# V from the raw input, normalised loads in a ring, and a levels' loop over pairs of chunks

### What does this kernel compute?

```python
xn = group_norm(x)                     # 32 groups, eps 1e-5
a = abs(xn)                            # per channel over all pixels:
q = floor(255 * (a - a.min()) / (a.max() - a.min()))
FQ, FK = high_pass(fft2(q)), low_pass(fft2(q))
Q, K = Wq @ FQ + bq, Wk @ FK + bk
mask = max(softmax(Q^T K / 16, axis=0)) @ max(Q)   # the softmax is over an axis of length 1
V = Wv @ xn + bv
x = x + V + V * mask
x = x + conv3x3(group_norm(x), weight)  # second layer, untouched
```

### What does the change do?

V is computed from the raw input: `Wv` is scaled in place by `rstd` for each input channel, and a product of the scaled `Wv` with the mean is subtracted from the bias. `xn` keeps the raw input, and normalised loads go into a ring of three 1,536-column slots, which only the extrema read. Levels are then formed from the raw input with scale and bias. 13 chunks of V come before the loop, in three pairs of PSUM banks. The loop works on 1,024 columns at a time, rounds in place, and multiplies one half of a V chunk per pair. The shift for ScalarE's sums comes from 128 columns and is taken after the first aggregate. TensorE gets 2 x 4 products whose result nobody reads, around the second group norm. Hardware loops in this part are written out. The diff, cut to its core:

```diff
-VLEAD = 11
+VLEAD = 13
+VPAIRS = tuple(range(2 * (CHUNKS - 1 - VLEAD)))
+NORM_AFTER = (8, 10, 12, 15, 17, 19)
-        v_first_ps = [psum[:, 2 * c:2 * c + 2] for c in range(LOADW // CHUNK)]
+        v_lead_ps = [psum[:, 2 * c:2 * c + 2] for c in range(VBANKS)]
+        v_loop_ps = [psum[:, b] for b in (4, 5, 2, 3)]
...
             for c in range(LOADS):
-                v = xn[:, 0, c * LOADW:(c + 1) * LOADW]
-                pool.tensor_scalar(v, v, rstd[:, 0, 0:1], nbias[:, 0, 0:1], ALU.mult, ALU.add).then_inc(s_xn[0], 1)
+                if c >= NSLOTS:
+                    pool.wait_ge(s_ext, 2 * (c - NSLOTS + 1))
+                pool.tensor_scalar(normed[:, c % NSLOTS], xn[:, 0, c * LOADW:(c + 1) * LOADW], rstd[:, 0, 0:1], nbias[:, 0, 0:1], ALU.mult, ALU.add).then_inc(s_xn[0], 1)
...
+            def levels(g):
+                if g > 1:
+                    act.wait_ge(s_T, 2 * g - 2)
                 for a in range(HALVES):
+                    act.activation(level[:, g % 2, a], xn[:, a, 2 * g * CHUNK:2 * (g + 1) * CHUNK], ACT.Abs,
+                                   bias=qz[:, 1, a:a + 1], scale=qz[:, 0, a:a + 1]).then_inc(s_level, 1)
...
+            for h in range(2 * VLEAD):
+                v_copy(h // 2, h % 2, v_lead_ps[h // 2 % VBANKS][:, h % 2])
+                if h in NORM_AFTER:
+                    normalise(NORM_AFTER.index(h))
...
+            for g in range(PAIRS):
+                levels(g)
+                v_copy_of_pair(g - 2)
...
+            def transposes(g):
+                if g == 0:
+                    v_of_pair(0)
+                pe.wait_ge(s_quant, 2 * g + 2)
+                for slot in range(2):
+                    c = 2 * g + slot
+                    if g > 0:
+                        pe.wait_ge(s_qT, c - 1)
+                    for t in range(CT):
+                        for a in range(HALVES):
+                            at = slot * CHUNK + t * P
+                            last = pe.transpose(qT_ps[:, slot, t, a * P:(a + 1) * P],
+                                                whole[:, g % 2, a, at:at + P], ident_h[:, :])
+                    last.then_inc(s_T, 1)
+                if g > 0:
+                    sums(2 * g - 2, 0, start=g == 1)
+                    sums(2 * g - 1, 1)
+                    v_of_pair(g)
...
+            def keep_clock(count):
+                for _ in range(count):
+                    pe.matmul(sums_ps[:, 0:2 * P], ident, cst[:, 0:2 * P], start=True, stop=True)
...
+            pe.wait_ge(s_wvr, 1)
+            pe.wait_ge(s_x[0][0], 16)
...
+            keep_clock(4)
             group_sums(1, 1, 2)
+            keep_clock(4)
+            pe.wait_ge(s_wvr, 2)
+            pe.wait_ge(s_x[1][0], 16)
...
+                if layer == 0:
+                    dve.wait_ge(s_wv, 16)
+                    dve.tensor_scalar(wv_sb[:, lo], wv_sb[:, lo], rstd[:, 0, lo:hi], None, ALU.mult).then_inc(s_wvr, 1)
...
+            def sample_shift():
+                dve.wait_ge(s_x[1][0], 16)
+                step(dve.bn_stats(sample[:, :], xn[:, 1, 0:P]))
+                dve.tensor_scalar(shift[:, :], sample[:, 1:2], -1.0, None, ALU.mult).then_inc(s_shift, 1)
...
+            def quantise(g):
                 for a in range(HALVES):
+                    dve.wait_ge(s_level, 2 * g + a + 1)
+                    dve.tensor_scalar(level[:, g % 2, a], level[:, g % 2, a], qz[:, 4, a:a + 1], ROUND,
                                       ALU.add, ALU.add).then_inc(s_quant, 1)
+                if g > 0:
+                    copy_tiles(2 * g - 2)
+                    copy_tiles(2 * g - 1)
...
-            step(load_stats(1, DVE_LOADS[0], 0, 0, 1))
-            dve.tensor_scalar(shift[:, :], stats[:, 1, 0, 1:2], -1.0, None, ALU.mult).then_inc(s_shift, 1)
+            group_norm(0, 0, 0, 1)
             dve.wait_ge(s_shift, 1)
-            group_norm(0, 0, 0, 1)
-            load_stats(1, DVE_LOADS[0], 0, 1)
-            extrema_of(0, 0)
+            load_stats(1, DVE_LOADS[0], 0)
+            extreme(0, 0, 0)
...
             group_norm(0, 1, 1, 2, act_at + len(ACT_LOADS))
+            extreme(0, 0, 1)
```

More of the change, by code:

```diff
@@ L60 @@
 PAIRS = CHUNKS // 2
-VLEAD = 11
-VPAIRS = CHUNKS - 1 - VLEAD
+VLEAD = 13
+VPAIRS = tuple(range(2 * (CHUNKS - 1 - VLEAD)))
+VBANKS = 3
+NSLOTS = 3
+NORM_AFTER = (8, 10, 12, 15, 17, 19)
 GROUPS = 32
@@ L210, in build @@
         scratch = fb("scratch", [P, 5632])
-        level = scratch[:, 0:2048].rearrange("p (s a n) -> p s a n", s=2, a=HALVES)
-        rounded = scratch[:, 2048:4096].rearrange("p (s a n) -> p s a n", s=2, a=HALVES)
-        whole = scratch[:, 2048:4096].bitcast(F16).rearrange("p (s a n w) -> p s a n w", s=2, a=HALVES, w=2)[..., 0]
+        level = scratch[:, 0:4096].rearrange("p (s a n) -> p s a n", s=2, a=HALVES)
+        whole = scratch[:, 0:4096].bitcast(F16).rearrange("p (s a n w) -> p s a n w", s=2, a=HALVES, w=2)[..., 0]
         qT = scratch[:, 4096:5120].bitcast(BF16).rearrange("p (s t c) -> p s t c", s=2, t=CT)
+        normed = scratch[:, 0:NSLOTS * LOADW].rearrange("p (s n) -> p s n", s=NSLOTS)
         wv_sb = scratch[:, 5120:5632].rearrange("p (a o) -> p a o", a=HALVES)
@@ L239, in build @@
         bv_sb = fb("bv_sb", [P, HALVES])
+        bv_centred = fb("bv_centred", [P, HALVES])
         stats = fb("stats", [P, HALVES, RCH, 6])
         shift = fb("shift", [P, 1])
+        sample = fb("sample", [P, 6])
         sums_x = fb("sums_x", [P, 3, len(ACT_LOADS)])
@@ L263, in build @@
         v_ps = psum[:, 4:6]
-        v_first_ps = [psum[:, 2 * c:2 * c + 2] for c in range(LOADW // CHUNK)]
+        v_lead_ps = [psum[:, 2 * c:2 * c + 2] for c in range(VBANKS)]
+        v_loop_ps = [psum[:, b] for b in (4, 5, 2, 3)]
+        v_mean_ps = psum[:, 7, 64:64 + HALVES]
         sums_ps = psum[:, 6]
@@ L286, in build @@
         s_shift, s_sums = sem("shift_ready"), sem("shifted_sums")
+        s_wvr, s_vmean, s_vbias = sem("wv_scaled"), sem("mean_product"), sem("v_bias_ready")
         s_xn = [sem("xn_ready0"), sem("xn_ready1")]
@@ L506, in normalise @@
             def normalise(i):
-                v = xn[:, 1, i * LOADW:(i + 1) * LOADW]
-                act.activation(v, v, ACT.Identity, bias=nbias[:, 0, 1:2], scale=rstd[:, 0, 1:2]).then_inc(s_xn[1], 1)
+                act.wait_ge(s_ext, 2 * (LOADS + i - NSLOTS + 1))
+                act.activation(normed[:, (LOADS + i) % NSLOTS], xn[:, 1, i * LOADW:(i + 1) * LOADW], ACT.Identity, bias=nbias[:, 0, 1:2], scale=rstd[:, 0, 1:2]).then_inc(s_xn[1], 1)
             def shifted_sums():
@@ L516, in shifted_sums, with v_copy @@
                                        func, bias=shift[:, :], accum_out=sums_x[:, k, n:n + 1]).then_inc(s_sums, 1)
-            def levels(c, slot, j, copy=True):
-                if past(c - 1):
-                    act.wait_ge(s_quant, 2 * c - 2)
+            def levels(g):
+                if g > 1:
+                    act.wait_ge(s_T, 2 * g - 2)
                 for a in range(HALVES):
[L522 to L527, removed]
+                    act.activation(level[:, g % 2, a], xn[:, a, 2 * g * CHUNK:2 * (g + 1) * CHUNK], ACT.Abs,
+                                   bias=qz[:, 1, a:a + 1], scale=qz[:, 0, a:a + 1]).then_inc(s_level, 1)
+            def v_copy(c, m, bank):
                 act.wait_ge(s_v, 2 * c + m + 1)
-                act.activation(value[:, m, bass.ds(c * CHUNK, CHUNK)], banks[:, m],
-                               ACT.Identity, bias=bv_sb[:, m:m + 1]).then_inc(s_vout, 1)
+                act.activation(value[:, m, c * CHUNK:(c + 1) * CHUNK], bank,
+                               ACT.Identity, bias=bv_centred[:, m:m + 1]).then_inc(s_vout, 1)
             act.wait_ge(s_cst, 16)
@@ L539, in _, with v_copy_of_pair @@
             act.wait_ge(s_sums, 2 * len(ACT_LOADS))
[L540 to L548, removed]
-            act.wait_ge(s_qz, 2)
-            alternating(act, lambda c, slot, j: levels(c, slot, j, copy=False), 0, 1)
-            alternating(act, levels, 1, VPAIRS + 1)
-            alternating(act, lambda c, slot, j: levels(c, slot, j, copy=False), VPAIRS + 1, PAIRS)
+            act.wait_ge(s_vmean, 1)
+            for m in range(HALVES):
+                act.activation(bv_centred[:, m:m + 1], v_mean_ps[:, m:m + 1], ACT.Identity, scale=-1.0,
+                               bias=bv_sb[:, m:m + 1]).then_inc(s_vbias, 1)
+            act.wait_ge(s_vbias, HALVES)
+            for h in range(2 * VLEAD):
+                v_copy(h // 2, h % 2, v_lead_ps[h // 2 % VBANKS][:, h % 2])
+                if h in NORM_AFTER:
+                    normalise(NORM_AFTER.index(h))
+            act.wait_ge(s_qz, 2)
+            def v_copy_of_pair(g):
+                if g in VPAIRS:
+                    h = VPAIRS.index(g)
+                    v_copy(VLEAD + h // 2, h % 2, v_loop_ps[h % 4])
+            for g in range(PAIRS):
+                levels(g)
+                v_copy_of_pair(g - 2)
+            v_copy_of_pair(PAIRS - 2)
```

(104 more changed lines are left out.)

### Where does the old version spend its time?

The page is one execution under the profiler, slowest core; times in us unless marked ns, Lnnn a source line. Parts: engine busy times, 40 slices in busy tenths (PEclk is TensorE's granted clock), DMA queues, the critical chain, the costliest instruction groups (busy, mean ns, idle before and its releaser), DMA issues.

```text
span 490.9 us, 6824 instructions
## 1 busy us (share of the span) xinstructions
PE 428.7 (87%) x2198; PEld 363.5 (74%) x2198; DVE 377.8 (77%) x626; ACT 219.9 (45%) x320; POOL 115.2 (23%) x148
## 2 busy tenths in 40 slices
PE   0066999998999999996169999999999999999994
PEld 0022444665677777774069999999999999999994
DVE  5689997656368999997879994894895886786760
ACT  1358537764688888886035213312411511421200
POOL 1164000000539988999600000000000000000000
PEclk9997899999999999999569999999999999999999
DMA  8953000114318888888200011002003003003003
GB/s 337 414 220 73 0 0 2 32 32 115 86 27 168 163 164 152 152 162 183 37 0 2 0 77 53 1 9 120 0 0 128 0 0 129 0 0 128 0 0 128
DMA packets 14438, 40.41 MB, mean 82 GB/s; under 512 B 1364, under 2 KB 8151, under 8 KB 14295
## 3 DMA queue, kind: packets, MB, share of 16 engines
q0 software_dynamic: 8400, 15.34, 16.6%
q1 hardware_dynamic: 6022, 24.89, 13.1%
HBM read 30.79 MB, written 9.44 MB: 82 GB/s over the span
## 4 chain that ended last, share of the span: by engine, by line
PE 64%; DVE 11%; ACT 10%; issue 5%; DMA 5%; POOL 2%; SPq 1%; DVEq 1%; ACTq 0%; POOLq 0%
PE psum L849 46%; PE psum L723 11%; DVE scratch L997 3%; DMA xn<-x 3%; ACT scratch L567 2%; ACT psum L558 2%; ACT scratch L561 2%; PE psum L822 2%; PE psum L705 2%; DVE stats L1031 2%; PE psum L716 2%; DMA value<-x 1%; DMA table_ring<-inverse 1%; DVE value L1023 1%; ACT u_w L570 1%
## 5 line engine op out<-in xcount | busy, mean ns | idle before, releaser
L849 PE MATMUL psum<-v_ring,u_w 128*128 128x384 f32 x1260 | 226.5, 342 | 0.0
L849 PEld LDWEIGHTS psum<-v_ring,u_w 128*128 128x128 f32 x1260 | 226.3, 188 | 0.0
L657 ACT ACTIVATE v_ring<-v_buf 128x768 fp32r<-128x768 f32 x35 | 29.6, 847 | 102.1 <-PE psum L849 94.4
L777 PE MATMUL psum<-wq_sb,scratch 128*128 128x256 f32 x288 | 72.8, 383 | 1.3 <-ACT scratch L567 1.3
L777 PEld LDWEIGHTS psum<-wq_sb,scratch 128*128 128x128 f32 x288 | 49.5, 190 | 13.7 <-DVE class_max L1006 1.4
L723 PE MATMUL psum<-xn,scratch 128*128 128x512 f32 (+1 forms) x120 | 56.9, 622 | 2.3 <-ACT value L529 2.3
L1109 DVE TENSOR_TENSOR v_ring<-v_buf,v_ring 128x768 fp32r<-128x768 f32 x35 | 33.4, 954 | 21.2 <-ACT v_ring L657 21.2
L723 PEld LDWEIGHTS psum<-xn,scratch 128*128 128x128 f32 x120 | 22.9, 199 | 27.2 <-issue 27.0
L923 DVE TENSOR_REDUCE ext<-xn (+1 forms) x24 | 40.1, 1744 | 0.9 <-POOL xn L385 0.6
L388 POOL DMA_DIRECT2D table_ring<-inverse x24 | 20.3, 847 | 85.6 <-PE psum L766 85.2
L997 DVE TENSOR_TENSOR scratch<-scratch,psum 128x768 f32<-128x768 f32 x24 | 22.8, 951 | 19.8 <-ACT scratch L561 15.2
(11 more groups left out here) (113 smaller groups left out, 597.7 us busy)
## 6 DMA issues: line engine op xcount, KB each, us to landing
xn<-x SPq DMA_DIRECT2D x12, 768.0 KB, 12.0
out<-value SPq DMA_DIRECT2D x6, 1536.0 KB, 5.2
value<-x POOLq DMA_DIRECT2D x21, 384.0 KB, 5.5
table_ring<-inverse POOLq DMA_DIRECT2D x24, 288.0 KB, 5.4
region_w<-wconv SPq DMA_DIRECT2D x6, 384.0 KB, 3.3
region_w<-forward SPq DMA_DIRECT2D x1, 1728.0 KB, 19.7
scratch<-x SPq DMA_DIRECT2D x3, 384.0 KB, 5.7
scratch<-wvT SPq DMA_DIRECT2D x1, 256.0 KB, 11.4
```

Of the source, the lines that this page charges most:

```text
L657: act.activation(split_part(p, 0), transformed(p), ACT.Copy).then_inc(s_hi, 1)
L777: pe.matmul(query_ps[:, d], fq[:, j, a, d * P:(d + 1) * P], wq_sb[:, a, :], start=a == 0, stop=False)
L849: last = pe.matmul(product(p, m).rearrange("p t w -> p (t w)"), u_w[:, n, p, wl, m * P:(m + 1) * P], v_ring[:, p % VS, vl, :, n // 3, n % ...
```

### How long did it take before?

| | before |
|---|---|
| median of 3 runs | 494.33 us |
| profiled execution, its own time | 492.71 us |
| profiled execution, its span | 490.9 us |
| busy: PE, DVE, ACT, POOL | 428.7, 377.8, 219.9, 115.2 us |
| level scales of half 1 ready (DVE, L936) | 76.9 us |
| first level on ScalarE (L522) | 78.16 us |
| first transposes on TensorE (L705) | 80.06 us |
| last sums of the loop end (L716), copied by DVE (L983) | 118.4 us |
| granted TensorE clock, 20 to 70 us in tens | 1.00, 0.75, 0.84, 0.90, 1.00 |

### Did it help?

New time over old: 0.986, so faster.

| | before | after |
|---|---|---|
| median of all runs | 493.79 us (490.83 to 494.84, 4 runs) | 486.10 us (483.96 to 487.79, 4 runs) |
| ratio to before, 95% interval | | 0.986 [0.9825, 0.9895] |
| span of the profiled execution | 490.9 us | 482.2 us |
| second V terms start on TensorE | 38.92 us | 34.28 us |
| V ahead of the loop ends (chunks) | 77.5 us (11) | 74.9 us (13) |

The kernel became faster by 1.4%. The ratio is not the quotient of the two medians, which would be 0.984; kernels are compared by such ratios and their intervals. The profiled execution of the changed kernel, 483.96 us, is the fastest of its four. Of the 8.7 us by which the span is shorter, 7.3 us are there when the last sums are copied.

A forecast was written before the change was run, and what follows sets the result against it. Up to 118.4 us, VectorE was taken to bound the front, then TensorE the levels' loop. The loop was to end at 113 instead of 118.4 us, so about 5.5 of 494.3 us go: 488.8 us, range 485.5 to 493.

The forecast's parts named there:

- the mechanism of the loop: Levels' loop: TensorE still sets the pace; a pair costs ScalarE about 3.0 us, VectorE 3.1 us, TensorE 3.55 us.
- the step on the front: Front, up to the level scales: nothing is won; scales come at about 77.5 instead of 76.9 us.
- The steady pace of a pair: Levels' loop, 1,024 columns: TensorE takes 0.90 + 0.88 + 1.77 = 3.55 us a pair instead of 5.3 us.
- The loop's length: Levels' loop: first transposes near 80.9 us, second pair ends at 87.4 us, seven more reach about 112 us.
- The allowance: Loop's start: 1 us added for a lower TensorE clock after the wait at 77 to 81 us, making 113 us.
- What follows is unchanged: After the levels' loop: nothing changes, so about 5.5 us of 494.3 us go.
- The slower way: ScalarE's ring wait delays V copies; eight V halves at half clock, 14 us more, about 502 us; slower by over 1%: 0.07.

### Why was the prediction right, and where it missed?

The forecast was 488.8 us with a range of 485.5 to 493 us; 486.1 us was measured. The direction and the mechanism of the loop held, and the step on the front did not: more of V fits in front of the level scales, and TensorE, which paces the levels' loop, has less to do in it.

**The main cause.** TensorE finished 13 chunks of V at 74.9 us, where the kernel before finished 11 at 77.5 us, so the loop holds 8 V halves of 1.72 us instead of 12. The extra TensorE time has two sources, both in the traces. The second V terms start 4.6 us sooner (34.28 instead of 38.92 us): VectorE ends the second norm 2.9 us sooner, and V doesn't wait 1.8 us for a normalised load. And 5.6 us less are lost on the way: before, 38.6 us held 32.7 us of products at full clock (6 x 0.86 + 16 x 1.72), with 2.28 us idle, and the other 3.6 us went to a lower clock (granted 0.52 at the start of the V terms and 0.62 from 48 to 52.5 us); after, 40.65 us hold 40.35 us. Together 10.2 us: 6.9 go to two more chunks, 0.8 to the product with the mean, and 2.6 us to an earlier end. With 11 chunks ahead of the loop in the changed kernel the sums were 5.7 us late and the gain shrank from 1.4% to 0.22% (ratio 0.9978, interval 0.9961 to 0.9996). With 13 chunks ahead in the kernel before, which has neither source, the kernel was slower, ratio 1.0042 (1.0019 to 1.0066). These two show the cause by time. How the two sources divide is read from traces: no run gives ScalarE its old order of normalisations and copies, so that the 2.28 us of idle time went with the new order is argued and not tested.

**"Nothing is won in the front" was wrong.** The step put the level scales at 77.5 us; they came at 75.45 us. It said that ScalarE's sums gate the second norm, took them to start 1.7 us sooner, and charged 2.3 us behind the norm: the reduction moved there (1.67 us) and 0.6 us for small steps. The gate was another. Before, VectorE's own statistics of half 1 were the last, at 31.72 us, as both reductions of the first load stood ahead of them; ScalarE's sums had ended at 31.15 us. Moving one reduction behind the norm therefore gave as much ahead of the norm as it cost behind it. After, VectorE's statistics end 2.9 us sooner, at 28.85 us, and ScalarE's sums, which start 2.2 us sooner (19.56 instead of 21.72 us), end at 29.01 us and are the gate. Of the 2.9 us, 1.7 us are the moved reduction; the rest comes mostly of waits that are now filled: VectorE waits 0.51 us instead of 1.28 us for the load of the sample, and no longer 0.81 us for TensorE's first group sums. VectorE joins the two from 29.11 instead of 31.75 us on, its first small operation takes 0.17 instead of 1.01 us, 0.6 us are given back behind it, and the second norm ends 2.9 us sooner. From there to the level scales it takes 1.4 us more than before, not 2.3 us. With the old order of VectorE's front put back alone, the scales came 1.0 us later and the sums 4.2 us later. V, and not the scales, held back the loop there: the second norm ended 2.7 us later, and the idle products, slowed to 3.66 us by a lower clock, held V for another 1.3 us. That V decides is seen best with V held back for one reduction: the scales stayed at 75.4 us, and the first level still came 3.4 us later. Both are readings of one trace each; the time ratios, 0.9905 and 0.9884, have intervals that overlap that of the changed kernel (0.9825 to 0.9895).

**The steady pace of a pair was right; the wide loop is not its reason.** 3.55 us were predicted for a pair, 3.48 us measured. But the prediction set 3.55 against 5.3 us as if the pairs brought that. The only difference on TensorE is one V half per pair instead of two; before, the last chunks had none. With the 512-column loop of before put back alone the sums were copied at 111.04 us, as with the wide loop, and the time ratio was 0.9862 (0.9831 to 0.9892) against 0.986. ScalarE and VectorE do less work in the wide loop (21.1 instead of 23.3 us for the levels, 13.1 instead of 16.8 us for the rounding), but neither sets its pace.

**The loop's length.** The first transposes were to start near 80.9 us, the second pair to end at 87.4 us and the sums to come at about 112 us, with 1 us added for a lower clock: 113 us. Measured were 78.75, 86.7 and 111.08 us. The allowance was of the right kind and too small: the first two pairs took 8.0 us where the sum has 6.5 us, and from 81.5 to 85 us the granted clock was 0.56, which costs about 1.5 us there. What made up for it is the start, which lay 2 us before the predicted one.

**"What follows is unchanged" was short by 1.4 us in the profiled execution.** From the copied sums to ScalarE's square root took 7.2 instead of 8.8 us. On the chain the first field products took 0.96 instead of 1.65 us and the V products of the last chunk 3.45 instead of 4.30 us, at a granted clock of 1.00 (114 to 117.5 us) instead of 0.81 (122 to 126.5 us). This isn't a lasting gain of the change: from their start, these V products took 3.60 us in the changed kernel, 5.29 us with the loop of before put back, and 3.60 us with the old front order, each behind the same waits (0.51 and 0.97 us). The medians differ by 7.7 us, close to the 7.3 us at the sums.

**The slower way did not happen.** ScalarE was to hold V back while it waited for a ring slot. Each normalisation began as soon as the V copy ahead of it ended, and TensorE ran without a gap from 36.92 to 74.93 us. The V half of the loop that a low clock hit was one, not eight: it took 3.13 us with the idle products left out and 3.20 us with V held back, instead of 1.88 us.

**The clock's share.** With the eight idle products left out alone, the first two V products behind the second norm took 3.78 instead of 1.98 us, V ahead of the loop ended 2.1 us later in that trace, and the ratio was 0.9917 (0.9883 to 0.9951). Three of its ten executions were as fast as the changed kernel all the same, so the products save time in most executions and not in each. The Trainium skill, page "TensorE: Matmul & The Clock Gate", Part 1, says that the throttled clock is the default and activity releases it, with two levels, 1.2 and 2.4 GHz; by that rule, products at the lower level take twice as long, and this trace agrees with 3.78 against 1.98 us.

### What carries over to other kernels?

When two engines take turns at setting the end, ask what fills the idle time of the later one: here TensorE's work was moved out of the loop that it paces, into the stretch that VectorE paces, and this pays only up to the moment when VectorE is done: with two more chunks moved in the kernel before, V ended 7 us behind the level scales and the kernel was slower by 0.42%. First make the filler work independent of the slow part (fold the scale into the weights and the mean into the bias), then move it. Before pricing a reordering, look in the trace which engine's work ends last at the gate. The moved reduction looked like a loss because ScalarE's sums were taken for the gate of the second norm, and was none because VectorE's own statistics, behind that reduction, ended 0.6 us after them. The wider loop relieved engines that already waited; here it was worth nothing by itself, and cost more at its start (3.2 us from the first level to the first transposes, and a wait of 1.9 us behind them).

### What did the runs show of the hardware?

Short waits of TensorE can cost more than their length. After 2.05 to 2.28 us of idle time the next 3 to 4.5 us ran at a granted clock of 0.50 to 0.62, and a hold of 1.8 us became 3.4 us. After 1.69 us of idle time, in the kernel before with 13 chunks ahead, it was 1.00. The idle products did not always keep the clock: in the kernel with the old front order, two gaps of 0.58 and 0.77 us between busy stretches were followed by 0.60 over the next 4 us, while gaps of 0.77 and 0.28 us in the changed kernel left it at 1.00.

After the same waits at the start of the loop (0.9 and 1.9 us), the first V half behind transposes took 1.88 us in the changed kernel, 2.29 us in the one with the old front order, and 3.13 and 3.20 us in those without idle products and with V held back. The Trainium skill, page "TensorE: Matmul & The Clock Gate", Part 1, says that the number of products that run at the lower clock varies from run to run; by that, milestones behind such a wait are uncertain, and the traces agree with up to 1.3 us on this V half.

A VectorE operation on 128x3 numbers took 1.01 and 1.00 us in the two kernels whose GpSimd was normalising beside it, and ended within 0.03 us of GpSimd's last normalisation (32.75 and 32.68 us). In the six kernels with the ring, where GpSimd had no work at that moment, it took 0.17 us. That GpSimd held it up is the likely reason, and no run tests it. If so, the ring, which makes GpSimd wait, took 0.8 us off the way to the second norm.
